# Expert tiles of two sizes, first expert loads issued ahead of the program change, and the cross layer norm in place

### Which function is being tuned?

```python
g = softmax(h @ Wr)                       # h: 2048 tokens x 256, Wr: 256 x 8
top2_w, top2_idx = top_k(g, 2)
top2_w = top2_w / sum(top2_w)
hid = relu(einsum("bsh,ehf->bsef", h, W1))         # W1: 8 x 256 x 1024
expert_out = einsum("bsef,efh->bseh", hid, W2)     # W2: 8 x 1024 x 256
y = sum(take_along(expert_out, top2_idx) * top2_w)
out = layernorm(h + y)
```

### Which lines change?

A tile is now a pair (256 rows) or a single (128 rows). An expert's rows fill pairs; a remainder of 1 to 128 rows goes to a single. There are 15 pairs and 9 singles, laid out as six times two pairs and one single, then three pairs, then three singles; pairs beyond 15 are split into singles. 24 tiles are computed, 39 blocks of 128 rows instead of 46. VectorE makes the low part of the second matrix for all tiles; GpSimd no longer does. The tables for singles, and each tile's scale, are made by the attention program; the slot and gate tables move from the head of the expert program into its steps 2 to 6. The attention program's SyncE issues the first two loads of the first matrix and of rows, and clears the ends of the expert regions one batch earlier. The cross layer norm writes straight into `x2`. 150 fill matmuls stand at the end of TensorE's attention program.

```diff
-NTILE = (B * S * TOP + E * (TILE - 1)) // TILE
+BLOCKS = B * S * TOP // P + E - 1
+ALL_PAIRS = BLOCKS // 2
+SINGLES = E + 1
+PAIRS = (BLOCKS - SINGLES) // 2
+SPLIT = ALL_PAIRS - PAIRS
+NTILE = PAIRS + SINGLES
...
-POOL_TILES = 18
+FILL_END = 150
+FILL_START = 0
-MOVE = 7
+MOVE = 0
...
-            if has(i, -2):
-                b = i - 2
-                wait(sp, C.ln_done, b + 1)
-                sp.dma_start(x2[:, bass.ds(b * TT, TT)], C.out[:]).then_inc(x2_written, 16)
...
-        sp.wait_ge(rest_ready, 1)
-        for e in range(E):
-            row = sp.value_load(R.rest[0:1, e:e + 1], min_val=0, max_val=E * ROOM - TILE)
-            sp.dma_start(R.xs_d[bass.ds(row, TILE)].rearrange("(n p) d -> p n d", p=P),
-                         R.zeros[:].unsqueeze(1).to_broadcast((P, TILE // P, D))).then_inc(mask_written, 16)
-        sp.wait_ge(x2_written, 16 * B)
-        sp.wait_ge(mask_written, 16 * (3 + E))
+        sp.wait_ge(owner_ready, 1)
...
+        load_first(0)
+        sp.wait_ge(source_ready, 1)
+        sp.wait_ge(scattered, 16 * TOP * TT * B)
+        for j in range(2):
+            row = sp.value_load(R.source[0:1, j:j + 1], min_val=0, max_val=E * ROOM)
+            sp.dma_start(R.xin[:, j], R.xs_d[bass.ds(row, TILE)].rearrange("(t p) d -> p t d", p=P))\
+              .then_inc(R.x_in[j], 16)
+            if j == 0:
+                load_first(1)
...
         schedule(iteration)
+        pe.wait_ge(max_read, C.through(B - 1))
+        fill(pm[:, 0, 0:P], FILL_END)
...
+    def column(j):
+
+        if j < 3 * SPREAD:
+            return j // 3 * 2 + j % 3 if j % 3 < 2 else ALL_PAIRS + j // 3
+        j -= 3 * SPREAD
+        return 2 * SPREAD + j if j < PAIRS - 2 * SPREAD else ALL_PAIRS + SPREAD + j - (PAIRS - 2 * SPREAD)
+
+    def blocks(j):
+
+        return XT if column(j) < PAIRS else 1
...
-        load_x(0, 0)
-        load_w1(0)
-        load_w1(1)
         load_w2(0)
-        load_x(1, 1)
...
-        pool.wait_ge(scale_ready, 1)
-
-        def low_w2(j):
...
-        for j in range(POOL_TILES):
-            low_w2(j)
         pool.wait_ge(slot_ready, 1)
...
         def hidden(j, u, i):
+            n_rows = blocks(j) * P
...
-                        last = pe.matmul(o, w1[:, u, a, k, f * P:(f + 1) * P], xT[:, u, b, k],
+                        last = pe.matmul(o, w1[:, u, a, k, f * P:(f + 1) * P], xT[:, u, b, k, 0:n_rows],
...
         def step(j, u, i):
             if not (j == NTILE - 1):
                 evac_x(j + 1, 1 - u)
+            if j == 0:
+                low_w1(1)
             low_hidden(j, u)
+            if j == 0:
+                low_w2(0)
             if j + 2 < NTILE:
                 low_w1(j + 2)
-            if POOL_TILES <= j + 1 < NTILE:
+            if 2 <= j < 7:
+                (slots, odd_slots, used_tiles, gates, factors)[j - 2]()
+            if j + 1 < NTILE:
                 low_w2(j + 1)
             if not (j == 0):
                 evac_y(j - 1, 1 - u, i - 1 + u)
```

More of the change, by code:

```diff
@@ L27 @@
 TILE = 256
-NTILE = (B * S * TOP + E * (TILE - 1)) // TILE
+BLOCKS = B * S * TOP // P + E - 1
[4 more added lines that the diff above has]
+NTILE = PAIRS + SINGLES
+COLUMNS = ALL_PAIRS + SINGLES
+assert 2 * PAIRS + SINGLES == BLOCKS and SINGLES - E <= 2 * SPLIT
 ROOM = B * S + TILE
@@ L224, in __init__ @@
         self.rstd = sb("rstd", [P, TT], F32)
-        self.out = sb("out", [P, TT, D], F32)
+        self.out = None if cross else sb("out", [P, TT, D], F32)
         if cross:
@@ L284, in attention @@
     before = sb("before", [P, E, E], F32)
-    passed = sb("passed", [P, NTILE, E], F32)
-    skipped = sb("skipped", [P, NTILE, E], F32)
+    passed = sb("passed", [P, ALL_PAIRS, E], F32)
+    skipped = sb("skipped", [P, ALL_PAIRS, E], F32)
+    key = sb("key", [P, 2 * E], F32)
+    key_source = sb("key_source", [P, 2 * E], F32)
+    key_owner = sb("key_owner", [P, 2 * E], F32)
+    match = sb("match", [P, SINGLES, 2 * E], F32)
+    matched = sb("matched", [P, SINGLES, 2 * E], F32)
+    single_f = sb("single_f", [P, 2, SINGLES], F32)
     owner_f = R.owner_f
-    start = sb("start", [P, NTILE], F32)
-    some = sb("some", [P, NTILE], F32)
-    source_f = sb("source_f", [P, NTILE], F32)
+    start = sb("start", [P, ALL_PAIRS], F32)
+    some = sb("some", [P, ALL_PAIRS], F32)
+    source_f = sb("source_f", [P, ALL_PAIRS], F32)
     rows_i = sb("rows_i", [P, B * S // TILE], I32)
-    tile_no_i = sb("tile_no_i", [P, NTILE], I32)
-    stage = sb("stage", [P, KT * F], F32)
-    raw = sb("raw", [P, 4, KT, D], F32)
+    tile_no_i = sb("tile_no_i", [P, COLUMNS], I32)
+    stage = R.raw1[:, 0]
+    raw = R.raw1[:, 1].rearrange("p (m k n) -> p m k n", m=4, k=KT)
     largest = sb("largest", [P, E * 2], F32)
@@ L854, in iteration @@
                         wait(pe, C.v_evac, i)
-                    transpose(C, C.out, x2T_full)
+                    transpose(C, x2[:, (i - 2) * TT:(i - 1) * TT], x2T_full)
                 if has(i, -2) and s == LOGITS:
@@ L990, in iteration @@
                     prepare(1, s - EARLY)
-                if has(i, 0) and s == MOVE:
+                if has(i, 0) and s == (MOVE if i > 0 else 7):
                     if i == 0:
@@ L1170, in route @@
         def route(b, step):
-            first = {0: 0, 1: 1, 2: 6, 3: 9, 4: 11}[step]
+            first = {0: 0, 1: 1, 2: 6, 3: 9, 4: 11, 5: 13}[step]
             c = Steps(dve, route_chain, 15, b)
@@ L1214, in route @@
                 dve.tensor_copy(slot[:], slot_f[:]).then_inc(slot_ready, 1)
+            if step == 4 and b == B - 2:
+                dve.tensor_tensor(R.rest[:], R.run[:], R.room[:], ALU.add).then_inc(rest_ready, 1)
+            if step == 5:
                 for k in range(TOP):
@@ L1246, in prepare, with scales @@
                 split_k(A, b)
+        def scales():
+            dve.wait_ge(largest_all_ready, 1)
+            c = Steps(dve, scale_chain, 3, 0)
+            c.link(dve.tensor_scalar(power[:], largest_all[:], LEAST, None, ALU.max))
+            c.link(dve.tensor_scalar(power[:].bitcast(I32), power[:].bitcast(I32), EXPONENT, None, ALU.bitwise_and))
+            scale, unscale = (t[:].rearrange("p e m -> p (e m)") for t in (R.scale, R.unscale))
+            c.link(dve.reciprocal(scale, power[:]))
+            c.done()
+            dve.tensor_scalar(unscale, power[:], 1.0 / W_SCALE, None, ALU.mult)
+            dve.tensor_scalar(scale, scale, W_SCALE, None, ALU.mult)
         def iteration(i, odd):
+            if i == B + 1:
+                scales()
             for s in range(H + LAG):
@@ L1274, in iteration @@
                     b = i - 2
-                    end(C, b, s, ((x2_written, 16 * b), (x2T_full, b), (scattered, 16 * TOP * TT * b)))
+                    end(C, b, s, ())
                     if s == LOGITS + 1:
@@ L1314, in _ @@
         setup.link(dve.tensor_tensor(R.behind[:], R.first[:], R.tiles[:], ALU.add))
[L1315 to L1318, removed]
+        paired = slice(0, ALL_PAIRS)
@@ new lines, in _ @@
+        setup.link(dve.tensor_tensor(passed[:], over(R.behind[:].unsqueeze(1), (P, ALL_PAIRS, E)),
+                                 over(R.tile_no[:, paired].unsqueeze(2), (P, ALL_PAIRS, E)), ALU.is_le))
+        setup.link(dve.tensor_reduce(owner_f[:, paired], passed[:], X, ALU.add))
+        dve.tensor_scalar(R.owner[:, paired], owner_f[:, paired], float(E - 1), None, ALU.min).then_inc(owner_ready, 1)
+        setup.link(dve.tensor_tensor(skipped[:], passed[:], over(R.tiles[:].unsqueeze(1), (P, ALL_PAIRS, E)), ALU.mult))
@@ new lines, in _ @@
+        setup.link(dve.tensor_tensor(passed[:], over(owner_f[:, paired].unsqueeze(2), (P, ALL_PAIRS, E)),
+                                 over(R.expert_no[:].unsqueeze(1), (P, ALL_PAIRS, E)), ALU.is_equal))
+        for m in range(2):
+            setup.link(dve.tensor_tensor(skipped[:], passed[:],
+                                     over(R.scale[:, :, m].unsqueeze(1), (P, ALL_PAIRS, E)), ALU.mult))
+            setup.link(dve.tensor_reduce(R.tile_scale[:, m, paired], skipped[:], X, ALU.add))
@@ new lines, in _ @@
+        route(B - 1, 5)
+        setup.link(dve.scalar_tensor_tensor(more[:], over(R.rows[:].unsqueeze(1), (P, E, B * S // TILE)), -float(P),
+                                            over(R.run[:].unsqueeze(2), (P, E, B * S // TILE)), ALU.add, ALU.is_lt))
+        setup.link(dve.tensor_reduce(R.odd[:], more[:], X, ALU.add))
+        setup.link(dve.tensor_tensor(R.odd[:], R.odd[:], R.tiles[:], ALU.subtract))
+        dve.tensor_reduce(R.odds[:], R.odd[:], X, ALU.add)
+        setup.link(dve.tensor_tensor(before[:], over(R.odd[:].unsqueeze(1), (P, E, E)), R.below[:], ALU.mult))
@@ new lines, in _ @@
+        dve.tensor_reduce(R.odd_rank[:], before[:], X, ALU.add)
+        setup.link(dve.tensor_scalar(key[:, 0:E], R.odd[:], -1.0, float(COLUMNS), ALU.add, ALU.mult))
+        dve.tensor_tensor(key[:, 0:E], key[:, 0:E], R.odd_rank[:], ALU.add)
```

(117 more changed lines are left out.)

181 lines of the change are left out of this document (96 added, 85 removed).

### What does the profiler show before the change?

How to read it: one execution, slowest core, us unless ns; L and a number is a source line. 1 busy time by engine, 2 the same in 40 slices (tenths; PEclk the granted TensorE clock), 3 DMA queues, 4 the chain that set the end, 5 groups by cost and what they waited for, 6 DMA issues and landing times. The chain is left out here.

```text
span 896.3 us, 16473 instructions
## 1 busy us (share of the span) xinstructions
PE 703.9 (79%) x6328; PEld 551.3 (62%) x6328; DVE 576.3 (64%) x1200; ACT 367.1 (41%) x617; POOL 354.4 (40%) x216
## 2 busy tenths in 40 slices
PE   3576788988888889889897775039999999999920
PEld 3445665766657657666565443029898888889810
DVE  7446566866877668667765262457786766678555
ACT  2032144434453444434534323036655655556213
POOL 6102220241122402411203011238999999960472
PEclk8769899999999999999999878559999999999965
DMA  8375758755776587546644400395756756768243
GB/s 181 66 149 107 114 86 113 128 114 68 138 135 110 108 115 131 116 67 134 121 89 134 57 16 22 130 310 171 279 189 239 272 198 235 243 239 283 72 144 114
DMA packets 101733, 128.57 MB, mean 143 GB/s; under 512 B 7672, under 2 KB 90520, under 8 KB 101656
## 3 DMA queue, kind: packets, MB, share of 16 engines
q1 hardware_dynamic: 80968, 95.54, 46.8%
q10 hardware_dynamic: 17616, 23.60, 9.0%
q0 software_dynamic: 3072, 8.39, 3.0%
HBM read 83.31 MB, written 16.53 MB: 111 GB/s over the span
## 5 line engine op out<-in xcount | busy, mean ns | idle before, releaser
L912 ACT ACTIVATE p<-ps 128x384 f32<-128x384 f32 (+1 forms) x256 | 132.3, 542 | 99.2 <-PE ps L675 49.9
L1526 PE MATMUL ph<-xTt,w 128*128 128x256 f16 x1104 | 126.3, 275 | 0.0
L1538 PE MATMUL py<-w,hid 128*128 128x256 f16 x1104 | 124.1, 273 | 0.0
L1067 DVE TENSOR_REDUCE cross_mx<-pm 128x2 f32<-128x512 f32 x128 | 84.2, 686 | 60.6 <-PE pm L639 60.6
L1526 PEld LDWEIGHTS ph<-xTt,w 128*128 128x128 f16 x1104 | 109.2, 99 | 13.2
L1538 PEld LDWEIGHTS py<-w,hid 128*128 128x128 f16 x1104 | 108.0, 98 | 12.5
L1484 POOL TENSOR_SCALAR raw<-raw,tile_scale 128x2048 f32<-128x2048 f32 x18 | 104.2, 5791 | 19.0 <-ACT w L1568 19.0
L1486 POOL TENSOR_TENSOR w<-raw,w 128x2048 f16<-128x2048 f32 x18 | 93.3, 5186 | 1.5
L1580 ACT ACTIVATE hid<-ph 128x512 f16<-128x512 f32 x92 | 54.6, 597 | 90.0 <-PE ph L1526 90.0
L1070 DVE TENSOR_REDUCE self_mx<-pm 128x3 f32<-128x384 f32 x128 | 68.2, 554 | 31.4 <-PE pm L644 30.2
L581 POOL DMA_INDIRECT sorted_x<-cross_out,slot x32 | 31.6, 987 | 142.3 <-DVE slot L1214 135.0
(11 more groups left out here) (262 smaller groups left out, 1262.9 us busy)
## 6 DMA issues: line engine op xcount, KB each, us to landing
raw<-w SPq DMA_DIRECT2D x46, 1024.0 KB, 6.6
stage<-w ACTq DMA_DIRECT2D x16, 1024.0 KB, 6.1
self_qs<-self_qp SPq DMA_DIRECT2D x48, 128.0 KB, 7.4
cross_ks<-cross_kp SPq DMA_DIRECT2D x48, 128.0 KB, 5.4
cross_qs<-cross_qp SPq DMA_DIRECT2D x48, 128.0 KB, 4.8
xin<-sorted_x SPq DMA_DIRECT2D x23, 256.0 KB, 5.5
sorted_y<-yt ACTq DMA_DIRECT2D x23, 256.0 KB, 6.4
self_ks<-self_kp SPq DMA_DIRECT2D x42, 128.0 KB, 8.7
```

Source lines behind the costliest of these rows:

```text
L912: act.activation(p[:, h % (2 * FOUR), 0:n], ps[:, h % 2, 0:n], ACT.Exp).then_inc(exp_done, 1)
L1067: last = dve.tensor_reduce(T.mx[:, :, h], bank.rearrange("p (t k) -> p t k", t=TT), X, ALU.max)
L1526: last = pe.matmul(o, w1[:, u, a, k, f * P:(f + 1) * P], xT[:, u, b, k], start=(n == k == 0), stop=(n == len(PRODUCTS) - 1 and k == KT - 1))
L1538: last = pe.matmul(py[:, u, t * D:(t + 1) * D], hid[:, u, a, f, t * P:(t + 1) * P], w2[:, j % 3, b, f], start=(f == n == 0), stop=(f == FT ...
```

### How long did it take before?

| | before |
|---|---|
| median of 3 runs | 893.89 us (892.32 to 895.65) |
| the profiled execution | 898.02 us, its span 896.3 us |
| PE busy | 703.9 us (79%) |
| DVE busy | 576.3 us (64%) |
| ACT busy | 367.1 us (41%) |
| POOL busy | 354.4 us (40%) |
| chain of waits, share by POOL | 23% (low part of the second matrix, 10% + 9%; gather 3%) |
| first gather on the chain starts | 838.53 us |
| HBM read / written | 83.31 MB / 16.53 MB |

### Did it help?

The kernel now needs 2.7% less time.

The changed kernel takes 870.12 us (median of 4 runs, 865.92 to 873.08) against 893.62 us before (892.32 to 895.65): a ratio of 0.9728, 95% interval 0.9692 to 0.9763, so 23.5 us faster. The profiled execution took 867.78 us, its span 866.0 us. The two profiled executions lie further apart (30.2 us) than the medians, since executions of one kernel scatter: 18 runs of the kernel before gave 890.51 to 900.25 us.

The account below looks back on a forecast made before the run. The expert stage was taken as bound twice, by GpSimd's low part of the second matrix and TensorE right behind it. 893.9 - 12 (handover) - 15 (tiles) = 867 us, range 856 to 880.

Parts of the forecast that it names:

- tile term: Expert tile loop: the 20 tiles holding rows took 231 us; now ending with the fifteenth pair, some 216, so 15 us go.
- The bound: Expert stage: GpSimd some 11 us a tile, TensorE 10.92; GpSimd out alone gains almost nothing, fewer rows are the gain.
- The step that failed: VectorE in the tile loop: weight parts at most 2.8 us, a pair 10.4, a single some 8.3, two pairs and a single 29.
- the loop's start-up: Start of the expert tile loop: raises six groups and three pairs from 208 us to some 216.
- The open question: TensorE in the tile loop: left open whether its shorter matmuls hide their weight loads; 27.4 to 30 us per group.
- The way to 908 us: Tile loop: weight loads and VectorE make every tile cost 12 us, 21 tiles 257 us; chance of a slower kernel 0.04.
- The handover: From attention to expert program: barrier hardly moves, TensorE's first large matmul near 587 us in place of 598.7, 12 us gained.
- The gather and the norm: End of the kernel, behind the tiles: the gather and the norm behind it keep their length.

### Why was the prediction right, and what it missed?

The prediction was 867 us, range 856 to 880; measured were 870.12. Its direction and its mechanism held, but that it came within 3 us is luck: two errors of opposite sign cancelled, a tile term 6.6 us too small and a start that took 8 us longer.

**The main cause.** The time fell because TensorE, after GpSimd was taken out of the tile loop, had fewer rows to multiply: from the first large matmul to the first gather it took 239.8 us before and 218.2 after, 21.6 us less. Neither part does it alone. With the second matrix's low part moved to VectorE and all tiles left at 256 rows, the stretch took 234.2 us, 5.6 less, at TensorE's 10.92 us a tile. With the two tile sizes and the work left on GpSimd it took 264.8 us, and the kernel 905.05 us, slower than before: GpSimd spent 10.5 us on every tile, whatever its rows. On top of the move, the two sizes bring 234.2 - 218.2 = 16 us. The tiles that the gather waits for were 20 of 256 rows, 40 blocks of 128; now they are 15 pairs and 7 singles, 37 blocks. Three blocks at half of 10.92 us are 16.4 us, an estimate. The gather also follows the last of these tiles sooner (below), and the slower first tiles of the loop give about as much back.

**The bound, right.** The prediction said that GpSimd and TensorE were almost level, that taking GpSimd out alone would gain almost nothing, and that fewer rows were the gain. The runs bear this out: GpSimd spent 11.19 us a tile and TensorE 10.92, taking GpSimd out alone gained 5 us (with the start put right, as told below), and with both parts the stretch lost 21.6.

**The size of the tile term, too small.** It gave 15 us where 21.6 came. The step that failed took VectorE's pass over a matrix as up to 2.8 us, and so 29 us on VectorE for two pairs and a single. The 2.80 was a mean of five, with one instance of 4.61 us; the other four took 2.35, and so did every pass after (2.34 to 2.35). The rows were read as those after GpSimd's last tile, but their window began while GpSimd was still at its last subtraction, and the slow pass ran beside it, in the kernel before:

```profile
794.34 5.51 POOL L1486 TENSOR_TENSOR w<-raw,w 128x2048 f16<-128x2048 f32 x1
...
797.39 4.61 DVE L1683 SCALAR_TENSOR_TENSOR w<-raw,tile_scale,w 128x2048 f16<-128x2048 f32 x1 [1.48 <-ACT w L1568]
```

VectorE needs about 26.6 us for the three tiles, worked out from its rows after, and TensorE sets the period, 27.35 us. So the output of the fifteenth pair ended 207.4 us after the first large matmul and not the forecast 216, though the loop's start-up took some 2 us more than was allowed for. Two smaller errors lie beside it. The prediction let the rows end with that pair; they reached one single further, which cost 5.5 us. And it kept the time from the last needed output to the gather, which fell from 8.8 to 5.3 us: the store is issued behind the next tile's `hidden`, now that of a single (2.69 us in place of 5.25). Together, 8.6 - 5.5 + 3.5 make the 6.6 us.

The open question, whether matmuls of 128 columns hide their weight loads, is settled: 48 of them take 2.68 us, 56 ns each, against 5.24 us at 256 columns. The Trainium skill (TensorE: Matmul & The Clock Gate, "Back-to-back issue gap") gives about 81 ns for 128 columns in a stream of weight loads and matmuls; the trace has 56, and the measurement decides. The way to 908 us, all tiles at 12 us, did not come about.

**The handover, right in size.** 12 us were forecast; from the last routing step to the first large matmul it took 36.0 us before and 25.2 after, 10.8 less. That the barrier between the programs would hardly move held as well (18.4 us after that step before, 18.9 after), though what came last was SyncE's second load of rows, not VectorE's tables. Issuing the first loads early is worth about 6 of the 10.8 us: with them back in the expert program the step took 31.2 us and the kernel 875.75. What carries the rest was not divided.

**What was missing: the start.** The prediction took everything ahead of the handover as unchanged. But in the kernel after, the second instruction of GpSimd's attention program, which makes the identity matrix, starts at 9.51 us in place of 1.50, and TensorE waits for what it makes. The change had removed GpSimd's work on the second matrix, and with it the last of GpSimd's switches of code, as the `MODIFY_POOL_CONFIG` records of the traces are read here; the switch for the all-reduce at the end of attention became the last one, and the next execution began with a wait. One multiplication of 128x8 numbers, put where GpSimd is idle, brings the start back to 1.50 us and the changed kernel to 858.97 us; one late all-reduce in the kernel before brings its start to 10.84 us and its time from 895.30 to 903.71 us. So the change gave back some 8 us of its gain in a place that it does not touch.

**The gather and the norm, taken as unchanged.** From the first gather to the end it took 57.8 us before and 55.7 after; 1.9 of these 2.1 us are the first gather instruction itself, 2.87 us before and 0.99 after.

The sum by stages: -21.6 (tiles), -10.8 (handover), -2.1 (gather to end) and +8.0 (start) make -26.5 us, against 23.5 between the medians; the rest lies within the scatter of the attention stage, which from GpSimd's second instruction to the last routing step took 555.5 to 561.2 us over the eight traces, with no clear difference between the two attention programs.

### What carries over to other kernels?

When two engines are level in a loop, cut both or expect little: in the stretch from the first large matmul to the gather, shifting the work alone gave 5.6 us, fewer rows alone cost 24.9, and both together gave 21.6. Take a duration for the sum from its single instances, and look at what ran beside the slow one before a mean is carried over. After a change, compare the two traces from their first microsecond on, also where the diff does nothing: what an engine did last can set how the next execution begins.

### What did the runs show of the hardware?

- **GpSimd's start depends on what it switched to last.** Over eight kernels, the second instruction of GpSimd's first program started at 1.50 us in the four whose last pair of `MODIFY_POOL_CONFIG` records stood ahead of a multiplication, and at 9.5 to 10.8 us in the four where it stood ahead of the all-reduce over partitions. Three runs that added only one operation moved it either way. Within an execution the same kind of wait showed as 5.6 to 6.8 us of idle time in front of the all-reduce, and 8 to 10 us in front of the small multiplication, with no instruction busy. The Trainium skill (GPSIMD Engine Reference, "Instruction dispatch") says that the first call into freshly loaded code pays about 6 us, with no visible profile instruction; the trace agrees in kind, with 5.6 to 10 us. That the loaded code stays from one execution to the next is inferred from the starts; no run showed the load itself.
- **VectorE and GpSimd hold each other up, but not evenly.** VectorE's pass over a matrix took 2.34 to 2.35 us in the changed kernel, with GpSimd idle. In the kernel before its mean over the first matrix was 2.83, but 20 of the 23 passes took 2.34 to 2.35 there too; the other three took 5.6 to 6.2. These three, and the one of 4.61 us over the second matrix, met a subtraction of GpSimd and ended 2.1 us after it had ended. The subtraction took 4.07 us at the least and up to 6.23 beside a pass. With two tile sizes and GpSimd at work the pass took 3.41 us on average, and an operation on 8 columns 5.30 us in place of 0.17: it began 0.2 us after a multiplication of GpSimd and ended with it. The Trainium skill (GPSIMD Engine Reference, "Key points") says that GpSimd shares its SBUF interfaces with VectorE, with contention for VectorE instructions that have two SBUF inputs or run in a two-port mode; the trace agrees for the pass, which reads two tiles in SBUF. Which case the operation on 8 columns falls under, no run shows.
